# Waiting for gathered rows pair by pair instead of once per step of six tiles

**Trace summary.** How to read it: one execution, slowest core, us unless ns; L and a number is a source line. 1 busy time by engine, 2 the same in 40 slices (tenths; PEclk the granted TensorE clock), 3 DMA queues, 4 the chain that set the end, 5 groups by cost and what they waited for, 6 DMA issues and landing times. The chain is left out here.

```text
span 2598.0 us, 50129 instructions
## 1 busy us (share of the span) xinstructions
PE 2206.0 (85%) x11128; PEld 1834.7 (71%) x11129; DVE 1059.8 (41%) x4124; ACT 674.2 (26%) x1717; POOL 1850.3 (71%) x1871
## 2 busy tenths in 40 slices
PE   3888998898887888788888878888888886999997
PEld 2667777777776777667676667667676775888886
DVE  6744444444444444343444434443444442111111
ACT  5822222222222222121212222222222222333332
POOL 1767777777777777777777777777777763666665
PEclk6989999999999989999998999999998997999999
DMA  8344333333333433333333333333334345444443
GB/s 249 99 128 114 113 113 113 113 113 112 114 113 110 115 112 113 111 113 111 113 113 111 113 111 113 113 113 111 113 111 113 113 121 154 64 63 66 66 65 56
DMA packets 147696, 285.55 MB, mean 110 GB/s; under 512 B 34084, under 2 KB 90454, under 8 KB 147542
## 3 DMA queue, kind: packets, MB, share of 16 engines
q0 software_dynamic: 97824, 238.37, 35.3%
q10 hardware_dynamic: 27758, 26.57, 3.1%
q1 hardware_dynamic: 22088, 20.31, 2.5%
HBM read 253.11 MB, written 33.09 MB: 110 GB/s over the span
## 5 line engine op out<-in xcount | busy, mean ns | idle before, releaser
L437 POOL DMA_INDIRECT ffn_w<-h_scratch,idx x1612 | 1557.3, 966 | 496.1 <-issue 481.2
L601 PE MATMUL psum<-ffn_w,S 128*128 x4704 | 1209.1, 411 | 285.9 <-SPq L360 150.4
L601 PEld LDWEIGHTS psum<-ffn_w,S 128*128 128x128 f32 x4704 | 931.8, 205 | 475.2 <-issue 345.9
L1093 DVE SCALAR_TENSOR_TENSOR S<-nodes,dstT,coef 128x128 f32 (+1 forms) x2352 | 659.1, 347 | 467.3 <-issue 348.7
L787 ACT ACTIVATE blk<-psum 128x256 f32<-128x256 f32 x392 | 150.6, 384 | 1232.1 <-PE psum L601 1232.1
L620 PE MATMUL psum<-bases_sb,aggT 128*128 128x256 f32 x1568 | 347.3, 380 | 0.1
L620 PEld LDWEIGHTS psum<-bases_sb,aggT 128*128 128x128 f32 x1568 | 298.7, 191 | 41.1 <-ACT aggT L796 0.2
L456 POOL DMA_INDIRECT out_rows<-coef,sidx x104 | 166.9, 1605 | 104.8 <-DVE coef L1274 88.3
L796 ACT ACTIVATE aggT<-psum 128x256 f32<-128x256 f32 x392 | 144.4, 368 | 304.8 <-PE psum L612 304.8
L1106 DVE SCALAR_TENSOR_TENSOR x<-psum,xt 128x256 f32<-128x256 f32 x49 | 20.8, 424 | 460.9 <-PE psum L620 453.7
L704 PE MATMUL psum<-coef,ffn_w 128*128 128x256 f32 x832 | 190.8, 383 | 0.8 <-ACT coef L857 0.8
(11 more groups left out here) (172 smaller groups left out, 1005.4 us busy)
## 6 DMA issues: line engine op xcount, KB each, us to landing
ffn_w<-h_scratch,idx POOLq DMA_INDIRECT x1612
xt<-in_x ACTq DMA_DIRECT2D x48, 128.0 KB
out_rows<-x ACTq DMA_DIRECT2D x48, 128.0 KB
xn_scratch<-xn ACTq DMA_DIRECT2D x48, 128.0 KB
ffn_w<-in_x SPq DMA_DIRECT2D x6, 896.0 KB, 10.7
h_scratch<-ffn_w SPq DMA_DIRECT2D x6, 896.0 KB
ffn_w<-in_L_ffn_W SPq DMA_DIRECT2D x8, 512.0 KB, 9.2
ffn_w<-in_L_ffn_W ACTq DMA_DIRECT2D x8, 512.0 KB, 9.3
```

What stands on the lines that cost most here:

```text
L437: g.indirect_dma_start(out=ring[:, at:at + D], out_offset=None, in_=h_dram, in_offset=bass.IndirectOffsetOnAxis(ap=idx[:, half, 2 * k + t: ...
L601: mm = t.matmul(acc[jj % 2][:, 0:D], S[:, jj % 2 * STEP + u, :], ring[:, bass.ds((first + u) % (2 * RING) * D, D)], start=False, stop=Fals ...
L1093: op = v.scalar_tensor_tensor(S[:, jj % 2 * STEP + u, :].rearrange("p (b n) -> p b n", n=WIN), window, dstT[:, bass.ds(first + u, 1)], c.t ...
```

**Old kernel.**

| what | before |
|---|---|
| median of 3 runs | 2598.7 us (2597.06 to 2599.47) |
| profiled execution | 2599.77 us, span 2598.0 us |
| TensorE matmuls busy | 2206.0 us (85%) |
| GpSimd busy | 1850.3 us (71%) |
| VectorE busy | 1059.8 us (41%) |
| ScalarE busy | 674.2 us (26%) |
| mean granted TensorE clock | 0.936 |

**Computes.**

```python
h = layernorm(x)                                   # 6250 x 256
weight = einsum('rb,bio->rio', w_comp, bases)      # 32 relations from 8 bases
msg = einsum('ni,rio->nro', h, weight)[src, edge_type] * edge_weight
x = x + relu(segment_sum(msg, dst, 6250))
z = layernorm(x)
_, idx = top_k(z @ Wg + bg, 2)
mask = one_hot(idx, 8).sum(axis=-2)
hid = gelu(einsum('td,edh->teh', z, W1) + b1)      # 512 hidden
y = einsum('teh,ehd->ted', hid, W2) + b2
x = x + einsum('ted,te->td', y, mask)
```

**Patch.** TensorE's one wait at the head of a step, for all six tiles, becomes three waits inside the step, each ahead of a pair of tiles and for the tiles up to the end of that pair. The waits for S are as before, and so are the matmuls and all other engines' code.

```diff
                 with pe.Fori(start, end) as g:
                     first = tile_of(pe, g, begin)
-                    pe.wait_ge(gathered, first + STEP)
                     for u in range(STEP):
                         if u % 2 == 0:
+                            pe.wait_ge(gathered, first + (u + 2))
                             pe.wait_ge(S_ok[u // 2], g + 1)
                         mm = t.matmul(acc[jj % 2][:, 0:D], S[:, jj % 2 * STEP + u, :],
                                       ring[:, bass.ds((first + u) % (2 * RING) * D, D)],
```

**After the run.** The kernel needs nearly the same time, 0.14% less.

| what | before | after |
|---|---|---|
| median of 22 runs each | 2597.57 us (2595.48 to 2600.03) | 2594.47 us (2591.42 to 2596.74) |
| profiled span | 2598.0 us | 2593.6 us |
| mean granted TensorE clock | 0.936 | 0.934 |

The ratio is 0.9986, with a 95% interval of 0.9980 to 0.9991: the kernel became about 3.1 us faster. The change adds two lines, so L601, L1093, L1160 and L1166 of before are L603, L1095, L1162 and L1168 of after.

What follows compares the result with a forecast made beforehand. The prediction took GpSimd's issuing of gathers, not TensorE, as the bound where the change acts. Its sum was 2598.7 - 1.4 = 2597.3 us, the one gain at TensorE's last landing wait, with a range of 2593.5 to 2601.0 us.

Steps and rivals of the forecast that it cites:

- GpSimd's issuing bounds this stretch: While TensorE multiplies gathered rows, 1612 gathers of 966 ns and the waits between them, 2038.5 us, fill nearly the whole stretch.
- TensorE's earlier starts in the middle of the stretch don't add up: In mid-stretch, 1.90 us of a 2.85 us step can move ahead, but finishing earlier only lengthens the next landing wait.
- GpSimd's chain of gathers stays as it is: In the gather stretch, the change leaves GpSimd's sequence of gathers unchanged, so nothing is gained there.
- longer gathers only as a risk: Shifted TensorE and VectorE work might lengthen each gather by 5 ns, 8 us in all, giving 2605 us; slower by over 0.2%: 5%.
- A gain of 1.4 us at the end of the gathers: At TensorE's last landing wait, the step at 2125.75 us after 1.49 us idle, a single gain of at most 1.5 us.

**Why the direction was right and the reason wrong.**

**The cause.** The kernel became 3.1 us faster (2594.47 against 2597.57 us, ratio 0.9986) because GpSimd's gather instructions collide less with VectorE. In the profiles, 26 gathers before met a comparison of 400 column numbers on VectorE in their first 150 ns, 23 of them 0.13 to 0.18 us longer for it, and 17 more met one together with a build of the matrix S. After the change seven met one, and lost 0.1 us together. That makes 4.8 of the 5.2 us by which the 1612 gathers became shorter. With these comparisons reading their numbers from PSUM, where 48 gathers met one and lost 0.03 us together, and without the change, the kernel took 2593.26 us against 2598.5 us; with the change as well it took 2594.43 us, no better.

The prediction gave 2597.3 us, a gain of 1.4 us, between 2593.5 and 2601.0 us. That the measured 2594.47 us lies in this range is luck, since the gain came by a way that its sum had put at nothing.

**GpSimd's issuing bounds this stretch: right.** With the building of S and the comparisons both reading from PSUM, a build took 343 ns instead of 346 and a comparison 625 instead of 419, yet the gathers fell from 1557.3 to 1525.4 us, the stretch between the first and the last of them from 2058.4 to 2027.2 us, and the kernel from 2599.96 to 2575.07 us. TensorE's clock isn't the reason: with the waits by pairs as well, at a mean granted clock of 0.936, as before, the kernel took 2576.06 us. What the gathers lose, their stretch loses.

**That TensorE's earlier starts in the middle of the stretch don't add up: right.** It waited 76.7 us less for landings and 63.4 us more for S. The work done ahead of the last landing was waited for elsewhere.

**"GpSimd's chain of gathers stays as it is": wrong, and this is the step that failed.** The change touches no instruction of GpSimd, and its waits stayed within 0.5 us. But the duration of a gather depends on what VectorE does in the gather's first 150 ns, and VectorE, which builds the next S when TensorE has released the last, was shifted with TensorE. The profile before gave a sign: a mean of 966 ns over a median of 947. The prediction took longer gathers only as a risk, 5 ns more for each, 8 us, and gave it the sign of a loss. Measured were 3 ns less for each.

**A gain of 1.4 us at the end of the gathers: not there in the change.** This was the only gain in the prediction's sum, which reckoned with a wait for landings there and with none for S. The last step began 7.36 us after the last gather, against 6.92 us before: it now waited 0.32 us for S, as did an earlier one 0.61 us. Where only the last eight blocks waited by pairs, the last step began 5.82 us after the last gather, but the kernel took 2597.9 us against 2598.5 us, a difference within the uncertainty. With the comparisons reading from PSUM it began 8.57 us after it with waits by pairs and 7.00 us with one wait per step. So whether pairs gain anything at the end stays open; no run shows 1.4 us. With waits by pairs everywhere but in the last eight blocks the kernel had the full gain, 2594.45 us.

**Why the collisions moved.** In the trace before, 17 of the 46 first comparisons in the stretch began 0.11 to 0.15 us ahead of the next gather, which they lengthened; after, 39 of 46 began 125 to 250 ns behind a gather's start, and lengthened none. Gathers start every 1.25 us, TensorE starts its steps on their landings, and VectorE builds when TensorE has released S, so the comparison, which comes behind a build, falls in a few places of the gather's period again and again. The waits by pairs shift them. This last link is read from the traces; no run shifted the comparison alone in time. That the shift went this way is luck, as nothing in the change aims at it, and the collisions with builds of S without a comparison stayed at 26.3 and 26.2 us.

**How long a collision holds the gather.** For 16 gathers of the trace before that began 0.11 us into the first comparison, 301 to 311 ns of it were left, and they took 171 to 183 ns longer than 946. For six that began 0.15 to 0.17 us into the second, 257 to 271 ns were left, and they took 128 to 141 ns longer. Here is one of the six:

```profile
1247.54 0.42 DVE L1166 TENSOR_SCALAR col_id<-nodes,slot 128x400 f32<-128x400 uint16 x1
1247.69 1.09 POOL L437 DMA_INDIRECT ffn_w<-h_scratch,idx  x1 [0.30 <-issue]
```

Each was lengthened by what was left of the comparison, less about 0.13 us. This fits a gather that runs unhindered for 0.13 us and then waits until the comparison has ended. But three gathers, one before and two after, that began only 0.02 to 0.03 us into a comparison, with 0.40 us of it left, lost nothing:

```profile
238.91 0.43 DVE L1162 TENSOR_SCALAR col_id<-nodes,slot 128x400 f32<-128x400 uint16 x1
238.94 0.95 POOL L437 DMA_INDIRECT ffn_w<-h_scratch,idx  x1 [0.30 <-issue]
```

The Trainium skill, in "SBUF — State Buffer", section "Who interferes with whom", states that VectorE and GpSimd share one pair of ports to SBUF, that a copy or tensor_scalar of VectorE can take it in a two-port mode, and that an instruction of VectorE with two SBUF inputs contends with one of GpSimd that reads SBUF. The traces agree on who collides: the comparison is a tensor_scalar from SBUF to SBUF, the build of S has two SBUF inputs, and both stopped lengthening gathers once one input came from PSUM, there as float32. The section also says that the one to issue first gets the pair for its whole instruction, while the other blocks fully. The delays of these 22 gathers agree, as they grow with what is left of the comparison. But a gather doesn't hold a comparison off for the whole of its 0.95 us: first comparisons that began 0.18 to 0.23 us into a gather took 411 to 421 ns, and second ones that began 0.60 to 0.67 us into one took 564 to 572 ns.

**What to carry to other kernels.**

Where one engine issues indirect DMAs back to back and sets the time, compare the mean and the median of its instruction. A mean above the median over a thousand or more instructions is a cost, and here it was 31 us, ten times what the change brought; look which instruction of VectorE runs at the start of the long ones, and try one input of it from PSUM. A change of waits on a third engine can move such collisions, so a small gain from it needn't be a property of the wait: test it with the collision removed.

**What the runs showed of the hardware that wasn't expected.**

- A gather instruction of 947 ns on GpSimd took 136 ns longer on average when it began 0.15 to 0.17 us into VectorE's second SBUF-to-SBUF comparison of 400 columns (6 gathers) and 176 ns longer when it began 0.11 to 0.15 us into the first (17 gathers), and 50 ns longer on average with a build of S (scalar_tensor_tensor, 128x128, two SBUF inputs) in its first 150 ns (528 gathers). With one input of VectorE from PSUM it stayed at 946 ns. There the numbers are float32 instead of uint16, and no run changed the place without the type.
- Reading one input from PSUM, as float32, cost the build of S nothing (343 ns instead of 346), and the comparison 206 ns (625 instead of 419).
- The contention goes both ways. The second comparison, by the duration in ns (minimum/median/maximum), before:

```profile
L1166 DVE TENSOR_SCALAR col_id<-nodes,slot x49: 419/424/569, 240.1 to 2155.8; 128x400 f32<-128x400 uint16 x49
```

and after, where 38 of 46 began 0.60 to 0.67 us into a gather:

```profile
L1168 DVE TENSOR_SCALAR col_id<-nodes,slot x49: 419/569/750, 242.1 to 2153.1; 128x400 f32<-128x400 uint16 x49
```

The 145 ns more cost nothing there, as VectorE doesn't bound the stretch.
